# The memory stage's attention: scores held with the opposite sign, and the vector instruction that turned the maxima taken out

**Trace summary.** How to read it: one execution, slowest core, us unless ns; L and a number is a source line. 1 busy time by engine, 2 the same in 40 slices (tenths; PEclk the granted TensorE clock), 3 DMA queues, 4 the chain that set the end, 5 groups by cost and what they waited for, 6 DMA issues and landing times.

```text
span 7335.1 us, 119453 instructions
## 1 busy us (share of the span) xinstructions
PE 6210.0 (85%) x26443; PEld 3698.4 (50%) x26443; DVE 5262.1 (72%) x19353; ACT 4308.1 (59%) x9562; POOL 2807.5 (38%) x4080
## 2 busy tenths in 40 slices
PE   5225597094999999999999999999999999999996
PEld 4215354062555555555555555555555555555554
DVE  3362254474888888888888788888887888878884
ACT  2121243053676667676777667666766676767774
POOL 2124301643343434343434444443434343434343
PEclk8556799596999999999999999999999999999997
DMA  4527343344222222222222222222222222222222
GB/s 145 143 58 265 88 133 101 67 102 117 54 63 60 70 54 63 60 59 64 60 63 59 70 60 63 59 70 53 69 53 72 53 69 54 59 64 66 57 59 75
DMA packets 460476, 563.59 MB, mean 77 GB/s; under 512 B 186323, under 2 KB 416632, under 8 KB 457459
## 3 DMA queue, kind: packets, MB, share of 16 engines
q1 hardware_dynamic: 397011, 455.12, 23.1%
q0 software_dynamic: 62752, 100.66, 5.4%
HBM read 348.01 MB, written 80.41 MB: 58 GB/s over the span
## 4 chain that ended last, share of the span: by engine, by line
PE 54%; DVE 11%; issue 7%; ACT 4%; DMA 1%; DVEq 0%; SPq 0%; ACTq 0%; POOL 0%
PE mem_ps_kv L2162 35%; PE mem_ps_z L2151 9%; DVE mem_wt L2471 5%; PE mem_ps_c L2237 3%; ACT mem_ex L2303 2%; PE mem_ps_c L2222 1%; PE mem_ps_c L2229 1%; DVE mem_mx L2527 1%; PE mem_ps_s L2212 1%; DVE mem_ps_s L2522 1%; PE mem_ps_s L2229 1%; PE mem_ps_s L2222 1%; DVE mem_ps_c L2522 1%; PE mem_ps_a L2182 1%; DVE mem_match L2615 1%
## 5 line engine op out<-in xcount | busy, mean ns | idle before, releaser
L2162 PE MATMUL mem_ps_kv<-mem_wt,mem_table 128*128 128x488 f32 x8064 | 4061.2, 585 | 212.6 <-DVE mem_wt L2471 198.2
L2303 ACT ACTIVATE mem_ex<-mem_ps_z,mem_lift 128x488 f32<-128x488 f32 x4032 | 2669.4, 665 | 919.7 <-PE mem_ps_z L2151 840.6
L2471 DVE SCALAR_TENSOR_TENSOR mem_wt<-mem_ps_z,mem_ex 128x488 f32<-128x488 f32 x4032 | 2652.0, 659 | 640.3 <-ACT mem_ex L2303 580.1
L2151 PE MATMUL mem_ps_z<-mem_Zc,mem_pick 128*128 128x488 f32 x4034 | 2731.1, 677 | 35.5 <-DVE mem_kvT L2675 17.6
L2162 PEld LDWEIGHTS mem_ps_kv<-mem_wt,mem_table 128*128 128x128 f32 x8064 | 1449.2, 190 | 1227.7 <-DVE mem_wt L2471 838.7
L2731 POOL DMA_INDIRECT mem_fetch<-lone_rows,mem_ids x1362 | 1342.5, 986 | 491.7 <-issue 418.5
L2151 PEld LDWEIGHTS mem_ps_z<-mem_Zc,mem_pick 128*128 128x128 f32 x4034 | 768.5, 191 | 672.9 <-issue 672.9
L2692 POOL TENSOR_TENSOR mem_cand<-mem_lists 122x64 f32<-122x64 f32 x635 | 131.9, 240 | 1714.9 <-DVEq L2414 1714.9
L2349 ACT ACTIVATE mem_fetch<-mem_fetch,mem_share 104x128 f32<-104x128 f32 x1376 | 543.1, 396 | 0.0
L2707 POOL TENSOR_TENSOR mem_S<-mem_S,mem_cut 122x256 f32<-122x256 f32 x127 | 78.0, 614 | 792.9 <-DVEq L2446 792.9
L2237 PEld LDWEIGHTS mem_ps_c<-mem_vv,mem_PT 91*91 91x91 f32 x3132 | 301.4, 164 | 125.7 <-issue 125.7
(11 more groups left out here) (369 smaller groups left out, 8476.3 us busy)
## 6 DMA issues: line engine op xcount, KB each, us to landing
mem_xc<-x3T_halves SPq DMA_DIRECT2D x522, 136.5 KB
mem_Zc<-mem_Zh SPq DMA_DIRECT2D x508, 122.0 KB
mem_Zc<-mem_Zl SPq DMA_DIRECT2D x508, 122.0 KB
mem_xb<-x3T_halves SPq DMA_DIRECT2D x252, 122.0 KB
moe_w<-w SPq DMA_DIRECT2D x42, 704.0 KB
mem_fetch<-lone_rows,mem_ids POOLq DMA_INDIRECT x1362
tok_patches<-in_patches SPq DMA_DIRECT2D x32, 588.0 KB, 6.1
route_raw<-in_tableT SPq DMA_DIRECT2D x8, 2048.0 KB
```

What stands on the lines that cost most here:

```text
L2151: mm(ps_z[(b * NT4 + n) % RING][:, 0:BLK], pick[:, n % NT8], Zc[:, b % 2, n // NT8], start=True, stop=True).then_inc(z_done, 1)
L2162: last = mm(ps_kv[b % 2][:, 0:BLK], table[:, n], wt[:, (b * NT4 + n) % RING], start=n == 0, stop=n == NT4 - 1)
L2303: run(ex[:, k], ps_z[k][:, 0:BLK], ACT.Exp, bias=lift[:, 0:1]).then_inc(ex_ready, 1)
L2471: stt(wt[:, k], ps_z[k][:, 0:BLK], 0.0, ex[:, k], ALU.is_ge, ALU.mult).then_inc(wt_ready, 1)
```

**Timings so far.**

| what | value |
|---|---|
| time, median of 3 runs | 7332.34 us (7330.69 to 7332.38) |
| profiled execution: own time, span | 7336.71 us, 7335.1 us |
| TensorE matmul busy | 6210.0 us (85%) |
| VectorE busy | 5262.1 us (72%) |
| ScalarE busy | 4308.1 us (59%) |
| GpSimd busy | 2807.5 us (38%) |
| TensorE busy in 3500 to 4500 us | 961.76 us of 1000 |
| VectorE, ScalarE busy in 3500 to 4500 us | 821.10 and 703.61 us of 1000 |
| granted TensorE clock in 3500 to 4500 us; in 7230 to 7335 us | 1.00; 0.50 |

**Computes.**

```python
k = jnp.einsum('bnhk,bnhkd->bnhd', kv_scores, keys_table[ind])
v = jnp.einsum('bnhk,bnhkd->bnhd', kv_scores, values_table[ind])
sim = jnp.einsum('bihd,bjhd->bhij', q, k)
neg = -jnp.finfo(sim.dtype).max
causal = jnp.tril(jnp.ones((n, n), dtype=bool))
sim = jnp.where(causal, sim, neg)
attn = jax.nn.softmax(sim, axis=-1)
out = jnp.einsum('bhij,bjhd->bhid', attn, v)
```

**Change tried.** The high and the low part of the keys (`ks`) are written with the opposite sign, by a factor in the copy and in the subtraction. The scores then come out negated, the mask is +1e30 in place of -1e30, and the row minimum is taken in place of the maximum; it is itself the bias, and the exponential takes its input times -1. The instruction at L2527 and the wait behind it go.

```diff
-C_MAX, C_NEGATE, C_EXP = (5, 6, 7), 7, (8, 8, 9)
+C_MAX, C_EXP = (5, 6, 7), (8, 8, 9)
...
-                    run(ks[0:C], ps_s[0:C, 0:TOK + 1], ACT.Copy).then_inc(kh_ready, 1)
+                    run(ks[0:C], ps_s[0:C, 0:TOK + 1], ACT.Copy, scale=-1.0).then_inc(kh_ready, 1)
...
-                    run(ks[0:C], kvT[0:C, t0:t0 + TOK + 1], ACT.Copy).then_inc(kh_ready, 1)
+                    run(ks[0:C], kvT[0:C, t0:t0 + TOK + 1], ACT.Copy, scale=-1.0).then_inc(kh_ready, 1)
...
                         run(pr[:, c, 0:(c + 1) * CP], score_at[c], ACT.Exp, bias=mx[:, c:c + 1],
-                            accum_out=sm[:, c:c + 1]).then_inc(e_ready, 1)
+                            scale=-1.0, accum_out=sm[:, c:c + 1]).then_inc(e_ready, 1)
...
-            NA, NCH = 6 * QUART + 3 * QUART + 4 + 2, CH + 3 + 1 + 1
+            NA, NCH = 6 * QUART + 3 * QUART + 4 + 2, CH + 3 + 1
...
-                    tt(ks[C:128], full, ks[0:C].bitcast(F32), ALU.subtract).then_inc(k_ready, 1)
+                    stt(ks[C:128], full, -1.0, ks[0:C].bitcast(F32), ALU.mult, ALU.subtract).then_inc(k_ready, 1)
...
                         step(dve_c, nc.vector.tensor_tensor_reduce(
                             out=score_at[c], in0=score_at[c], in1=tri[:, c, 0:(c + 1) * CP], scale=1.0,
-                            scalar=-3e38, op0=ALU.add, op1=ALU.max, accum_out=mx[:, c:c + 1]))
-                if p == C_NEGATE:
+                            scalar=3e38, op0=ALU.add, op1=ALU.min, accum_out=mx[:, c:c + 1]))
+                if p == C_MAX[-1]:
                     sync(3)
-                    step(dve_c, ts(mx[:], mx[:], -1.0, None, ALU.mult))
-                    sync(4)
                     v.sem_inc(max_ready, 1)
...
-    out["tri"] = np.where(t[None, None, :] > t.reshape(CH, CP).T[:, :, None], np.float32(HIDDEN), np.float32(0))
+    out["tri"] = np.where(t[None, None, :] > t.reshape(CH, CP).T[:, :, None], np.float32(-HIDDEN), np.float32(0))
```

**Outcome.** Change in run time: -1.3%.

The kernel with the change takes 7235.07 us (median of 4 runs, 7232.84 to 7236.19) against 7331.81 us before in the same sessions, a ratio of 0.9867 with a 95% interval from 0.9851 to 0.9882: 96.7 us less. The forecast was 7270 us, with a range that ended at 7240.

The account below looks back on a forecast made before the run. The prediction took TensorE to bound the loop, with 198.2 us of waits for VectorE's masked tiles. 57 us in the loop and 4.78 us behind it made 62 us, 7332 - 62 = 7270 us, range 7240 to 7302 us.

Parts of the forecast that it names:

- What bounds the kernel: Loop of the heads: TensorE is the bound, but its product L2162 waited 198.2 us for VectorE's masked tiles, about 0.79 us a window.
- The path: Loop window: ScalarE stood 0.62 us for turned maxima, its exponentials came late, VectorE's tiles after them, TensorE then stood 1.10 us.
- ScalarE and VectorE both come forward by about 0.30 us a window: Loop: both engines gain about 0.30 us a window, less than TensorE's wait, so most should reach TensorE.
- What is removed: Sign turn L2527 goes: 76.47 us in 253 instructions in the loop, 4.78 us in 8 behind it.
- the handover: Loop: ScalarE started 0.09 us after the sign turn's end; this stays, now behind the third minimum.
- I take three quarters of 76.47 us, 57 us: Loop gain: part is taken back where ScalarE or VectorE next meets GpSimd's results or its own queued waits.
- Behind the loop: After the loop everything is serial, so all 4.78 us of the sign turn there count.
- Nothing added: Copies and exponentials take a constant factor, the low part keeps 274 columns in one instruction, mask and minimum stay one instruction.
- The strongest way to a slower kernel: Low part's new form or minimum takes 0.35 us a window longer, ending at about 7345 us; slower had chance 0.02.

**Why the prediction was too low, and where its path was wrong.**

**The main cause.** The change gains 96.7 us (7331.8 to 7235.1 us, ratio 0.9867 [0.9851, 0.9882]) because, once in each of 261 windows, the instruction that turned the sign of three maxima stood, for 0.31 us in the mean and with a wait for its result behind it, ahead of two things: the softmax's exponentials on ScalarE and VectorE's own next work. Without it, ScalarE starts 0.35 us earlier after the third maximum (0.44 to 0.09 us) and VectorE 0.34 us earlier (0.68 to 0.35 us), and TensorE gets its masked tiles earlier. With an instruction of that kind put back at that place, in the changed kernel, the time was 7335.0 us; with the same instruction a step later, behind the report to ScalarE, it was 7257.4 us. The place alone is 77.6 us, or 0.30 us a window.

**What bounds the kernel: right.** The prediction took TensorE's 198.2 us of waiting for masked tiles in the loop as what there was to gain. The wait fell to 119.2 us.

**The path: wrong in the larger part.** The prediction had ScalarE wait for the turned maxima, its exponentials come late by that, VectorE's tiles after them, and TensorE stand 1.10 us for such a tile. That tile, begun at 4036.28, did not wait for a late exponential: its own had ended at 4034.52. In all 252 windows of the loop before, the exponential of the first masked tile behind the maxima had been over for at least 0.49 us when the tile began. VectorE itself was late, by the sign turn and the wait for its result. At the product of this first tile 75.6 us of the loop's 99.6 arise; the two products behind it, where many tiles do follow right on ScalarE's exponential, bring 19.6 us. One pair of runs delays VectorE alone: with a reciprocal behind the report, a subtraction of 1.36 us in 28 windows was replaced by a reduction of 0.20 us, ScalarE's start stayed at 0.09 us, and the time fell from 7255.1 to 7231.7 us. The prediction's "ScalarE and VectorE both come forward by about 0.30 us a window" holds all the same (0.35 and 0.34 us), which is why its sum starts near the right number. No run held up ScalarE alone, so the smaller part, ScalarE's, rests on the traces.

**What is removed: nearly right.** It counted 76.47 us of the instruction in the loop and 4.78 us behind it. It held the handover to be unchanged, but there had been two dependent steps, maximum to sign turn and sign turn to report, and one is left. ScalarE's start comes forward by 0.346 us a window for an instruction of 0.311 us, so the second step is 0.035 us, or 9 us in 261 windows.

**The term that was too small: "I take three quarters of 76.47 us, 57 us".** A quarter was taken off because the time might move into another wait. In the loop hardly any of that was seen. An added instruction of 0.172 us on the path cost 41.7 us against the same one off it, 0.16 us in each of 261 windows, and the 36.5 us by which the sign turn was longer than that (312 against 172 ns, 261 times) cost 38.2 us. With the subtraction replaced in both kernels, the one with the sign turn in its old place (80.5 us of it in all) took 87.1 us more than the one with a reciprocal behind the report. TensorE's waits for the first masked tile had room for it: 109.7 us in 112 windows before, and still 38.5 us in 91 windows after. The full 81.3 us of the instruction would have given 7251 us.

**The term that was missing: a neighbour of the instruction.** In 28 windows a subtraction of the memory reads follows on VectorE, with both inputs in SBUF. Before, it took 1.045 us each time, as it ran into an addition of GpSimd and ended with it; after, starting earlier, it took 0.21 us in 21 windows and 1.04 us in seven, 0.415 us in the mean, 17.7 us less in all. With a reciprocal off the path, it took 1.36 us, and the kernel was 20.1 us slower than the changed one; with the subtraction replaced by a one-input reduction of 0.20 us, that loss was gone (7231.7 us), the reciprocal still there. How much of the 96.7 us it brought has three estimates: 11.9 us, what the same replacement gained in the kernel before; 9.6 us, the 96.7 less the 87.1 us between two kernels without it; and 13.4 us, the 20.1 us scaled from 26.6 us of subtraction to 17.7. So it is about 10 to 13 us, and as medians of the same kernel differ by a few us, no closer. The quarter (19.1 us), the second step (9 us) and this one come to about 40 us; 34.7 us were missing from the forecast.

**Behind the loop: too high.** All 4.78 us were counted there, and 3.4 us came. Of the 4.78, 3.8 lay in two sign turns of 2.57 and 1.22 us, stretched beside GpSimd; after, the chain of waits passes in that stretch through GpSimd's reads (L2729) and the arrival of the last one (3.15 us). That a part of the gain was lost to these reads is read from the chain alone and was not tried.

**Nothing added: right.** The low part took 439 ns in the median before and after from `kvT`, the third mask and reduction 436 ns in the mean in both. The strongest way to a slower kernel, a dearer form of these, did not occur: the changed kernel with a sign turn put back took 7335.0 us against 7332.4 us before, ratio 1.0004 [0.9994, 1.0013].

**What to carry to other kernels.**

Here a tiny instruction between a result and the report of it cost about its whole recorded length plus one handover, once a pass. So price such an instruction at its mean, not its median (311 against 212 ns here), and take no discount without a row that names the next wait. Ask of both sides what it holds up: the engine that waits for the report, and the engine that runs it. To see which one counts, take the late tile, look for the end of its input, and see whether the tile began right behind it or long after. If nobody waits for its result, report first and run it afterwards: here that place alone was worth 77.6 us, partly because the instruction then ran while VectorE stood anyway. And when an instruction is removed, look at what follows it on the same engine: if that one is several times longer than others of its size and lies beside an instruction of GpSimd, a small shift can change its length: here 0.34 us turned 1.045 us into 0.21 us in most windows.

**What the runs showed of the hardware.**

**A sign turn of 91x3 elements took 0.16 to 2.57 us, and what GpSimd did had much to do with it.** Of the 261 in the kernel before, 127 took 0.16 or 0.17 us, and none of these began while a tensor-tensor instruction of GpSimd ran; of the 134 longer ones 99 did. The reciprocal of the same three columns took 171 to 174 ns in all 261 executions at the same place, 99 of which began while such an instruction ran. The Trainium skill has a rule for it, on the page "SBUF — State Buffer", section "Who interferes with whom": VectorE shares one pair of its SBUF ports with GpSimd, needs it for a second SBUF tensor input or for a two-port mode, which `tensor_scalar` can enter and `tensor_reduce` cannot, and one of the two blocks for the other's whole instruction. The traces agree for VectorE: the sign turn and the subtraction stretched to as much as 2.57 and 1.375 us, the 104x48 reduction in its place took 202 to 205 ns in all 28. That GpSimd in turn is blocked hardly shows: its additions beside which the subtraction took 0.21 us were recorded at 1.28 to 1.30 us, against 1.27 us in the median of all.

**The longest one ran beside two instructions of GpSimd.** This is the kernel before in the stretch behind the loop, first VectorE and then GpSimd.

```profile
7246.64 2.57 DVE L2527 TENSOR_SCALAR mem_mx<-mem_mx 91x3 f32<-91x3 f32 x1
```

```profile
7246.69 1.27 POOL L2742 TENSOR_TENSOR mem_fetch<-mem_fetch 104x512 f32<-104x512 f32 x1
7247.91 1.26 POOL L2744 TENSOR_TENSOR mem_fetch<-mem_fetch 104x512 f32<-104x512 f32 x1
7249.26 1.26 POOL L2747 TENSOR_TENSOR mem_fetch<-mem_fetch 104x512 f32<-104x512 f32 x1
```

The second of them follows on the first without a gap in the record, and VectorE's ended only at 7249.21, in the gap of 0.09 us before the third. Who is first is a matter of hundredths: the subtraction took 0.21 us in the 21 windows of the kernel after in which it was recorded 0.05 to 0.065 us ahead of GpSimd's second addition (3017.12 against 3017.18, for one), and 1.35 to 1.375 us with the reciprocal behind the report, where it was 0.01 to 0.04 us ahead (1877.72 against 1877.74); the sign turn above was 0.05 us ahead and was stretched.
